# A vision tower layer on eight cores: order of projections and of the phase work in front

**Trace summary.** The page is one execution under the profiler, slowest core; times in us unless marked ns, Lnnn a source line. Parts: engine busy times, 40 slices in busy tenths (PEclk is TensorE's granted clock), DMA queues, the critical chain, the costliest instruction groups (busy, mean ns, idle before and its releaser), DMA issues.

```text
span 339.3 us, 7669 instructions; the slowest of 8 cores (332.9 to 339.3 us)
## 1 busy us (share of the span) xinstructions
PE 270.7 (80%) x3084; PEld 242.0 (71%) x3084; DVE 213.3 (63%) x371; ACT 164.2 (48%) x446; POOL 156.6 (46%) x129
## 2 busy tenths in 40 slices
PE   0026667648599999998367979998889899999996
PEld 0026567647499998886245748788778689999996
DVE  1999988999752466639515479697788575531111
ACT  2986727356715022233265398789679726030000
POOL 3496799899700028377903557200000252950000
PEclk9998779787879999999559979999999999999999
DMA  6906989754591297300330210300000030411111
GB/s 198 360 20 249 352 258 306 211 173 112 124 261 50 98 228 297 124 0 2 125 124 0 81 44 3 125 2 2 0 3 3 0 120 6 156 47 35 48 46 48
DMA packets 17203, 37.66 MB, mean 111 GB/s; under 512 B 9840, under 2 KB 12432, under 8 KB 13840
## 3 DMA queue, kind: packets, MB, share of 16 engines
q1 hardware_dynamic: 15872, 28.76, 27.7%
q0 software_dynamic: 1152, 8.39, 7.0%
q10 hardware_dynamic: 144, 0.02, 0.0%
HBM read 24.57 MB, written 8.40 MB: 97 GB/s over the span
## 4 chain that ended last, share of the span: by engine, by line
PE 60%; POOL 14%; DVE 9%; issue 7%; ACT 6%; DMA 3%; DVEq 0%; POOLq 0%; ACTq 0%; SPq 0%
PE pI L1295 30%; PE pS L1295 16%; POOL work L413 4%; POOL work L414 4%; PE pT L1397 3%; PE pO L1414 2%; PE pS L1386 2%; DMA logdt<-in_log_dt 2%; DMA stage<-in_panels 2%; PE pW L696 2%; ACT pr L1123 1%; POOL rs L1075 1%; PE pW L716 1%; POOL wsum L1053 1%; POOL phase L391 1%
## 5 line engine op out<-in xcount | busy, mean ns | idle before, releaser
L1123 ACT ACTIVATE pr<-pr,top 128x128 f32<-128x128 f32 x128 | 49.6, 395 | 7.0 <-DVE top L1241 7.0
L696 PE MATMUL pW<-pick,base 128*128 128x32 bf16 x768 | 21.2, 185 | 29.7 <-POOL pick L367 23.0
L1075 POOL TENSOR_TENSOR rs<-rs,rope 128x512 f32<-128x512 f32 x10 | 20.7, 2068 | 48.6 <-DVE KT L1193 25.4
L696 PEld LDWEIGHTS pW<-pick,base 128*128 128x128 bf16 x768 | 20.6, 102 | 30.0 <-POOL pick L367 23.0
L1295 PE MATMUL pI<-w,th 128*128 128x256 f32 x176 | 33.6, 290 | 1.3 <-DVE x L1280 1.0
L1280 DVE TENSOR_TENSOR x<-pI,x 128x256 f32<-128x256 f32 x37 | 15.6, 420 | 30.4 <-PE pI L1295 30.3
L716 PE MATMUL pW<-work 128*64 128x64 f32 x512 | 22.4, 249 | 14.7 <-POOL work L413 4.4
L716 PEld LDWEIGHTS pW<-work 128*64 128x64 f32 x512 | 20.2, 162 | 16.7 <-issue 9.9
L1397 PE MATMUL pT<-ident,pr 128*128 128x128 f32 x128 | 20.9, 287 | 12.3 <-ACT pt L1135 11.9
L1135 ACT ACTIVATE pt<-pT 128x512 f32<-128x512 f32 x32 | 18.8, 589 | 24.2 <-PE pT L1397 17.4
L1295 PEld LDWEIGHTS pI<-w,th 128*128 128x128 f32 x176 | 27.2, 191 | 2.2 <-DVE x L1280 1.7
(11 more groups left out here) (237 smaller groups left out, 817.9 us busy)
## 6 DMA issues: line engine op xcount, KB each, us to landing
stage<-in_panels SPq DMA_DIRECT2D x10, 1024.0 KB, 7.1
base<-in_bases POOLq DMA_DIRECT2D x8, 1024.0 KB, 7.4
wf<-wfs SPq DMA_DIRECT2D x4, 1024.0 KB, 8.4
stage<-wf SPq DMA_DIRECT2D x4, 1024.0 KB, 4.9
x<-x_tok SPq DMA_DIRECT2D x4, 512.0 KB, 12.0
out_tokens<-x SPq DMA_DIRECT2D x16, 128.0 KB, 1.9
x_tok<-xk SPq DMA_DIRECT2D x10, 128.0 KB, 3.6
wfs<-x_tok SPq DMA_DIRECT2D x2, 512.0 KB, 4.5
```

Of the source, the lines that this page charges most:

```text
L696: last = nc.tensor.matmul(pW[n % 2 if n < LATE else 1][:, i, OB * b:OB * (b + 1)], base[n % NBASE][:, b, P * i:P * (i + 1)], pick[:, NPART ...
L1075: nc.gpsimd.tensor_tensor(both(rs[r % 2][:]), both(rs[r % 2][:]), sin, ALU.mult).then_inc(sin_done, 1)
L1123: last = nc.scalar.activation(v, v, ACT.Exp, scale=-1.0, bias=top[par][:, 4 * j + m:4 * j + m + 1], accum_out=sums[par][:, 4 * j + m:4 * j ...
```

**Old kernel.**

| | us |
|---|---|
| time, median of 3 runs | 340.91 (339.5 to 341.61) |
| the profiled execution's own time | 341.11 |
| its span, slowest core | 339.3 (cores 332.9 to 339.3) |
| TensorE busy | 270.7 (80%) |
| VectorE busy | 213.3 (63%) |
| ScalarE busy | 164.2 (48%) |
| GpSimd busy | 156.6 (46%) |

**Reference program.**

```python
def reference(x, cls_tok, log_dt, Lambda, wq, wk, wv, wo, bases, alphas):
    # token mixer: a kernel K[h, l] from 64 complex exponentials
    P = dt_Lambda[..., None] * pos - P_max[..., None]
    h = einsum('chn,hnl->chl', Wc, exp(P)).real            # 32 x 128 x 1024
    h = concatenate([broadcast(cls_tok), h], axis=1)       # 129 tokens
    h = h + attn(layernorm(h), wq, wk, wv, wo)             # 32 heads, 8 of keys and values, rope, causal
    W_q = sum(alphas * bases, axis=0)                      # 4 matrices of +-1
    return h + einsum('bsi,oi->bso', layernorm(h), W_q)
```

**Modification.** In the front, VectorE makes the parts of alpha (what `pick` is made of) before the phases, and the rounding of phase A after the phases D and Y; GpSimd makes the first two chunks of `pick` before the product for phase A, and subtracts the rounded phase A only when phase C is done. ScalarE copies two chunks of weights before its first sine. In the transformer, the class token's keys and those of the first two quarters of the tokens come first, then query blocks 0 to 3, then the values of images 0 and 1; the values of images 2 and 3 and query block 4 go into attention unit 0. In the first three units all four score quarters stand together, and the steps of the exponentials follow a table. Panels 4 and 8 take the place of the keys, panels 5 and 9 that of the values.

```diff
--- before.py
+++ after.py
@@ -256,8 +256,9 @@
         turned = sem("p_turned")
         high_ready = sem("p_high_ready")
         low_ready = sem("p_low_ready")
-        p1_low = sem("p_second_panel_low")
-        mem["tokens_multiplied"], mem["tokens_evicted"], mem["early_low"], mem["rows_turned"] = multiplied, evicted, low_ready, turned
+        key_low = sem("p_key_panel_low")
+        mem["tokens_multiplied"], mem["tokens_evicted"], mem["early_low"], mem["rows_turned"], mem["key_panel_low"] = (
+            multiplied, evicted, low_ready, turned, key_low)
 
         def tile_parts(t, half):
 
@@ -367,15 +368,17 @@
                 G_.tensor_tensor(pick[:, cols], deltab[:].unsqueeze(1).broadcast_to(shape),
                                  v[:, cols].unsqueeze(2).broadcast_to(shape), ALU.mult).then_inc(pick_ready, 1)
 
+            pool.wait_ge(parts_ready, 1)
+            make_pick(range(0, 2))
             pool.wait_ge(turns_ready, 1)
             G_.tensor_tensor(grid(A2, NA), *outer(turns[:], "A"), ALU.mult).then_inc(a_phase, 1)
 
             pool.wait_ge(a_round, 1)
-            G_.tensor_tensor(A2, A2, whole[:, 0:SZ["A"]], ALU.subtract).then_inc(a_reduced, 1)
-            pool.wait_ge(parts_ready, 1)
-            make_pick(range(0, 2))
             make_pick(range(2, CHUNKS))
             load_bases(NBASE)
+
+            pool.wait_ge(c_phase, 2)
+            G_.tensor_tensor(A2, A2, whole[:, 0:SZ["A"]], ALU.subtract).then_inc(a_reduced, 1)
             load_bases(NBASE + 1)
 
             pool.wait_ge(mag_ready, 1)
@@ -415,7 +418,7 @@
             norm_parts(STEPS)
 
             pool.wait_ge(mem["split_high"], 2)
-            pool.wait_ge(p1_low, 1)
+            pool.wait_ge(key_low, 1)
             G_.tensor_tensor(mem["w0"][:, 1].rearrange("p i n -> p (i n)"), mem["stage"][0][:],
                              mem["w0"][:, 0].rearrange("p i n -> p (i n)").bitcast(F32),
                              ALU.subtract).then_inc(mem["split_low"], 2)
@@ -452,15 +455,14 @@
             magnitudes("C")
             magnitudes("A")
 
+            copy_weights(0)
+            copy_weights(1)
             act.wait_ge(y_phase, 1)
             nc.scalar.activation(sin_y, phase_y[:], ACT.Sin, scale=TURN).then_inc(y_sin, 1)
             act.wait_ge(y_sin, 1)
             nc.scalar.activation(half2, two(sin_y[:, 2 * H:4 * H]), ACT.Square).then_inc(half2_ready, 1)
             act.wait_ge(d_phase, 1)
             nc.scalar.activation(D1a[:], D2, ACT.Abs).then_inc(d_abs, 1)
-            act.wait_ge(a_reduced, 1)
-            nc.scalar.activation(A1[:], A2, ACT.Abs).then_inc(a_abs, 1)
-            copy_weights(0)
             act.wait_ge(c_phase, 2)
             for k, t in enumerate((C1, C2)):
                 nc.scalar.activation(t[:], t[:], ACT.Sin, scale=signs[:, 2 * k:2 * k + 1],
@@ -468,12 +470,14 @@
             act.wait_ge(d_abs, 1)
             nc.scalar.activation(pD[:], D1a[:], ACT.Sin, scale=-TURN, bias=signs[:, 6:7]).then_inc(d_sin, 1)
             nc.scalar.activation(D2, D2, ACT.Sin, scale=TURN).then_inc(d_sin, 1)
-            copy_weights(1)
+            copy_weights(2)
+            act.wait_ge(a_reduced, 1)
+            nc.scalar.activation(A1[:], A2, ACT.Abs).then_inc(a_abs, 1)
             act.wait_ge(a_abs, 1)
             nc.scalar.activation(A1[:], A1[:], ACT.Sin, scale=-TURN, bias=signs[:, 6:7]).then_inc(a_sin, 1)
-            copy_weights(2)
+            copy_weights(3)
             nc.scalar.activation(A2, A2, ACT.Sin, scale=TURN).then_inc(a_sin, 1)
-            for n in range(3, LATE):
+            for n in range(4, LATE):
                 copy_weights(n)
 
             def high_parts(t):
@@ -541,6 +545,9 @@
 
             V = nc.vector
             dve.wait_ge(loaded, 32)
+            V.tensor_tensor(lam2[:, 0:1], lam[:, 0:1], lam[:, 0:1], ALU.mult)
+            link(V.tensor_tensor(lam2[:, 1:2], lam[:, 1:2], lam[:, 1:2], ALU.mult))
+            V.tensor_tensor(lam2[:, 0:1], lam2[:, 0:1], lam2[:, 1:2], ALU.add)
             dve.wait_ge(dt_ready, 1)
             link(V.tensor_scalar(g[:, 0:1], lam[:, 0:1], 0.0, None, ALU.is_gt))
             for i in range(2):
@@ -555,17 +562,6 @@
                 e = slice(E0[name], E0[name] + NEXP[name])
                 last = V.tensor_scalar(eshift[:, e], exps[:, e], g[:, k + 1:k + 2], None, ALU.add)
             last.then_inc(a_ready, 1)
-            dve.wait_ge(a_ready, 1)
-            V.tensor_scalar(turns[:], a[:, 1, :], 1.0 / TWO_PI, None, ALU.mult).then_inc(turns_ready, 1)
-            turns_p = pG[:, 0:H]
-            V.tensor_tensor(lam2[:, 0:1], lam[:, 0:1], lam[:, 0:1], ALU.mult)
-            V.tensor_tensor(lam2[:, 1:2], lam[:, 1:2], lam[:, 1:2], ALU.mult)
-            link(V.tensor_scalar(turns_p, a[:, 1, :], 1.0 / TWO_PI, None, ALU.mult))
-
-            V.tensor_tensor(lam2[:, 0:1], lam2[:, 0:1], lam2[:, 1:2], ALU.add)
-
-            k_d, k_y = whole[:, 2048:3072], whole[:, 3072:3584]
-            link(V.tensor_tensor(grid(pD[:], ND), *outer(turns_p, "D"), ALU.mult))
             dve.wait_ge(alpha_loaded, 32)
             V.tensor_copy(deltab[:], delta[:])
             for k in range(NPARTS):
@@ -574,8 +570,13 @@
                     link(last)
                     link(V.tensor_tensor(alpha[k + 1][:], alpha[k][:], alpha_part[:, :, k], ALU.subtract))
             last.then_inc(parts_ready, 1)
-            dve.wait_ge(a_phase, 1)
-            V.tensor_scalar(whole[:, 0:SZ["A"]], A2, MAGIC, MAGIC, ALU.add, ALU.subtract).then_inc(a_round, 1)
+            dve.wait_ge(a_ready, 1)
+            V.tensor_scalar(turns[:], a[:, 1, :], 1.0 / TWO_PI, None, ALU.mult).then_inc(turns_ready, 1)
+            turns_p = pG[:, 0:H]
+            link(V.tensor_scalar(turns_p, a[:, 1, :], 1.0 / TWO_PI, None, ALU.mult))
+
+            k_d, k_y = whole[:, 2048:3072], whole[:, 3072:3584]
+            link(V.tensor_tensor(grid(pD[:], ND), *outer(turns_p, "D"), ALU.mult))
             link(V.tensor_scalar(k_d, pD[:], MAGIC, MAGIC, ALU.add, ALU.subtract))
             V.tensor_tensor(D2, pD[:], k_d, ALU.subtract).then_inc(d_phase, 1)
 
@@ -585,6 +586,8 @@
             link(V.tensor_scalar(yv[:, 1], z[:, :, 1, :], 0.5 / TWO_PI, None, ALU.mult))
             link(V.tensor_scalar(k_y, pU[:], MAGIC, MAGIC, ALU.add, ALU.subtract))
             V.tensor_tensor(phase_y[:], pU[:], k_y, ALU.subtract).then_inc(y_phase, 1)
+            dve.wait_ge(a_phase, 1)
+            V.tensor_scalar(whole[:, 0:SZ["A"]], A2, MAGIC, MAGIC, ALU.add, ALU.subtract).then_inc(a_round, 1)
 
             f_c = part("C")
             link(V.tensor_tensor(grid(f_c, NC), *outer(turns_p, "C"), ALU.mult))
@@ -664,7 +667,7 @@
                     dve.wait_ge(mem["split_high"], 1)
                     V.tensor_tensor(mem["w1"][:, 1].rearrange("p i n -> p (i n)"), mem["stage"][1][:],
                                     mem["w1"][:, 0].rearrange("p i n -> p (i n)").bitcast(F32),
-                                    ALU.subtract).then_inc(p1_low, 1)
+                                    ALU.subtract).then_inc(key_low, 1)
                 if i == LOW_AFTER:
                     low_parts(0)
                 u = i % DEEP
@@ -743,6 +746,7 @@
 
 UNIT = [(0, 0), (1, 0), (2, 0), (0, 1), (1, 1), (2, 1), (3, 0), (3, 1)]
 UNITS = len(UNIT)
+FIRST_UNITS = 3
 
 KEY_PARTS = (slice(0, 2), slice(2, 4))
 CLS = NB
@@ -765,43 +769,50 @@
 
     x = lambda tile: [("x", tile, 0), ("x", tile, 1)]
     y = lambda tile: [("y", tile, 0), ("y", tile, 1)]
-    s = [("ns", 2), ("n", 2), ("ns", 3), ("cv",), ("n", 3)] + x(2) + [("kp", 0)] + x(3) + [("kp", 1)]
-    s += [("split", 2), ("v", 0), ("cvt",), ("v", 1), ("low", 2), ("ck",)]
-    s += [("v", 2), ("ckt",), ("v", 3), ("split", 3), ("low", 3), ("k", 0)]
-    s += [("split", 4), ("k", 1)]
-    s += [("low", 4), ("split", 5)]
-    s += [("q", 0), ("low", 5), ("q", 1), ("split", 6), ("q", 2), ("low", 6), ("q", 3)]
-    s += [("split", 7), ("q", 4), ("sums", 6), ("low", 7)]
-
     o = lambda b, half, *panels: [("o", p, b, half) for p in panels]
+    s = [("ns", 2), ("n", 2), ("ns", 3), ("ck",), ("kp", 0), ("n", 3)] + x(2) + [("kp", 1)] + x(3) + [("split", 2)]
+    s += [("cv",), ("ckt",), ("cvt",), ("low", 2), ("k", 0), ("split", 3), ("k", 1), ("q", 0), ("low", 3), ("q", 1)]
+    s += [("split", 4), ("q", 2), ("low", 4), ("q", 3), ("v", 0), ("v", 1)]
+
     fill = {
-        (0, 1): [("q", 5)], (0, 2): [("sums", 7)], (0, 3): [("split", 8)],
-        (1, 1): [("q", 6), ("low", 8)], (1, 2): [("sums", 8)], (1, 3): [("oc", 0)],
-        (2, 0): [("q", 7)], (2, 1): [("oc", 1)], (2, 2): [("split", 9)], (2, 3): [("low", 9), ("oc", 2)],
-        (3, 0): o(0, 0, 0), (3, 1): o(0, 0, 1) + [("sums", 9)], (3, 2): o(0, 0, 2), (3, 3): o(0, 0, 3) + o(1, 0, 0),
-        (4, 0): [("oc", 3)], (4, 1): o(1, 0, 1), (4, 2): o(1, 0, 2) + [("ms", CLS)], (4, 3): o(1, 0, 3) + o(2, 0, 0) + [("m", CLS)],
-        (5, 0): y(CLS)[:1], (5, 1): o(2, 0, 1), (5, 2): y(CLS)[1:] + o(2, 0, 2), (5, 3): o(2, 0, 3) + o(0, 1, 0),
```

(49 more changed lines are left out.)

**After the run.** The changed kernel takes 322.56 us (median of 4 runs, 322.1 to 323.46), against 340.9 us before.

The account below looks back on a forecast made before the run. The prediction took TensorE to bound the kernel from 93 us, and VectorE and GpSimd the front before 88 us. It summed 340.9 - 7 (new order) - 3 (front) to about 331 us, between 323 and 340 us.

Parts of the forecast that it names:

- a hole from 160 to 190 us: Between the projections and 200 us: TensorE busy only 18.4 of 30 us, the first 20 at clock 0.59 and 0.56.
- The moved work is 10.9 us: Query block 4 and two value projections, about 5.4 us each part, moved into attention to fill 11.6 us of idle time.
- the 16 us of idle time and low clock: In attention: 11.6 us idle, plus 10.2 us busy at 0.57 becoming about 5.8 us; 7 us counted as saved.
- Scores, exponentials and the next panel wait for each other: Chain in attention's start, said to show why TensorE idles, with a panel's transfer of 5.7 us in it.
- The front gives 3 us: Ahead of the sines: delays of 3.3 us (one-column operation) and 1.6 us (writes of C) may go; 3 us counted.
- The hole may move on to a later unit, to 345 us: Late evictions and splits hold units 0 to 2's exponentials, adding 4 us at unit 3; slower by over 1%: 0.10.

**Why the prediction was right in direction and too small.**

The kernel went from 340.9 to 322.56 us, 18.3 us faster. **The main cause is that TensorE got projections to do inside attention's first unit, during VectorE's masks and ScalarE's exponentials, instead of ahead of it. With the two value projections and query block 4 alone put back ahead of attention, the changed kernel took 333.41 us, and 10.3 us of the gain were gone.** In the changed kernel these projections run as one block of 11.57 us between the scores of units 0 and 1; with them put back, TensorE sat 4.96 us in that place waiting for VectorE's masks. A second cause was in the kernel before: a weight copy on ScalarE waited for its transfer with ready exponentials behind it. Moving that copy and its low part later, with nothing else changed, gave 6.0 us.

Point by point:

- *TensorE bounds the kernel from 93 us, with a hole from 160 to 190 us.* Right. TensorE lost 15.7 us of idle time and 3.3 us of busy time of the span's 19.0 us, and in the windows from 160 to 180 us its granted clock is 1.00 where it was 0.59 and 0.56 (full speed is 2.4 GHz, half of it 1.2 GHz; 0.59 and 0.56 are mostly the lower level). Before, it had been idle for 6.9 of the 10 us from 160 us on.
- *The moved work is 10.9 us, and the same work can fill the hole.* Right, and near in size: the moved block takes 11.57 us in the changed kernel, and putting it back ahead of attention cost 10.3 us.
- *Of the 16 us of idle time and low clock I count 7.* **This is the step that failed.** It discounted the filling because ScalarE's exponentials and VectorE's masks keep their turns. They do, but that makes the pace of a unit, and hardly a price for what TensorE does meanwhile: in the changed kernel attention lasted 120.3 us with the moved work inside and 117.8 us with it put back ahead, 2.5 us for 11.57 us of matmuls. The transformer's new order alone took 327.82 us, 13.4 us less than before, where 7 were counted.
- *Scores, exponentials and the next panel wait for each other, with a transfer of 5.7 us.* The prediction named this chain, and gave no price to breaking it. In the kernel before, ScalarE waited 6.20 us for panel 8, with four exponentials behind it whose input was ready, and the panel waited for head sums that stood behind query block 4's rope on GpSimd. With panel 8's high and low part alone moved to later in the list of the kernel before, it took 334.78 us, 6.0 us less (ratio 0.9825, 0.9775 to 0.9874). In the changed kernel that copy waits for no transfer. Beside the moved work, the new order gave 3.1 us (13.4 - 10.3), or 5.2 us by another reckoning: the changed kernel with the projections put back is still 7.8 us faster than the one before (ratio 0.9772), and 2.6 of these are the front's. That this rest is the freed exponentials is argued and not shown. Moving the copy earlier in the changed kernel was meant to hold them up again, but the panel was already there, and the time stayed (322.94 us).
- *The front gives 3 us.* Right in size: the front's edits alone took 338.88 us, 2.6 us less (0.9923, 0.9896 to 0.995). The one-column product beside GpSimd went from 3.46 to 0.16 us and the two writes of C from 4.01 to 2.59 us. The 16 steps began at 39.5 us instead of 41.5 us (medians over the cores).
- *The hole may move on to a later unit, to 345 us.* It didn't: attention as a whole took 2 us less, and the difference at its end, 17.3 us, is the difference at the end of the span.

The range ended at 323 us, because it was drawn around a sum with 7 us for the new order. The sum with what the runs gave, 2.6 + 13.4 us, is 16.0 us or 324.9 us, which would have been inside the range; the last 2 us of the measured 18.3 lie within the intervals of these ratios. Part of them may be the first projection, which the new order makes one of keys: with the front's edits alone TensorE waited 1.86 us for the values' low part ahead of it, in the changed kernel not at all. It began 0.7 us earlier with the front's edits alone, 1.0 us with the order alone and 3.6 us with both. How much of the end that is was not tried alone.

**What to carry to other kernels.**

Where a dependent chain (scores, masks, exponentials, transposes) sets the pace and TensorE waits, independent matmuls placed inside it can cost little: here 11.57 us of them made attention 2.5 us longer and saved 10.3 us of the kernel's time. So count their full length up to TensorE's idle time there, and discount for a limit that a row shows, rather than by halves. On an engine that works through a list in order, a copy that waits for a transfer holds all that stands behind it: look for instructions whose input is ready while their engine waits, and put the copy behind them. A wait in the chain that the change breaks is a term of the sum, beside the work that is moved.

**What the runs showed of the hardware.**

GpSimd and VectorE hold each other up, in both directions, and the trace shows on which operations. GpSimd's rope product in the changed kernel, beside VectorE's low part of a panel and alone:

```profile
115.91 2.27 DVE L1230 TENSOR_TENSOR wl<-stage,wh 128x2048 fp32r<-128x2048 f32 x1
```

```profile
116.09 3.24 POOL L1091 TENSOR_TENSOR rs<-rs,rope 128x512 f32<-128x512 f32 x1 [2.14 <-DVE rs L1205]
...
121.53 1.29 POOL L1091 TENSOR_TENSOR rs<-rs,rope 128x512 f32<-128x512 f32 x1 [0.82 <-DVE rs L1205]
```

The product takes 1.29 us alone and 3.24 us when it begins 0.18 us behind a VectorE operation of 2.27 us with two SBUF inputs: 2.09 us of waiting and 1.15 us of work. The other way round, the kernel before had VectorE's one-column product take 3.46 us beside a GpSimd product that had begun 0.22 us earlier. In the front of the changed kernel, VectorE's operations that read PSUM ran beside a GpSimd product of 3.67 us and kept their time:

```profile
12.03 3.67 POOL L374 TENSOR_TENSOR phase<-turns,eshift 128x2048 f32<-128x2048 f32 x1
12.06 1.23 DVE L580 TENSOR_SCALAR work<-pD 128x1024 f32<-128x1024 f32 x1
```

The Trainium skill, SBUF — State Buffer, section "SBUF: two separate sides", calls the port pair that the two share an exclusive lock, held for the whole instruction, which a VectorE operation with two SBUF inputs needs against a GpSimd operation that reads SBUF. These rows agree with it. The same wait stood in the hold-up of the kernel before: the rope of query block 4 began at 154.41 us, 0.19 us behind a VectorE low part of 2.27 us, and took 3.26 us.
